# Combining the experts' rows in the last stage: VectorE alone, or ScalarE, VectorE and GpSimd in a chain

### What is the reference?

```python
x = x + attention(ctx, ctx, layernorm(x))        # 4 x 1024 tokens of 256 numbers
t = layernorm(x)
gates, idx = top_k(t @ gate_w.T, 2)              # two of eight experts for each token
gates = softmax(gates)
shared = silu(t @ shared_w1.T) @ shared_w2.T     # hidden size 1024
selected = sum over k of gates[k] * expert[idx[k]](t)
out = x + shared + selected
```

### What was edited?

ScalarE multiplies the second expert's rows of a tile by their gates in place, at the end of its work of a beat. VectorE multiplies and adds the first expert's rows (one instruction for each tile), and GpSimd adds the scaled second rows. Four tiles are now taken in each of beats 3 to 10, on ScalarE and VectorE alike. A buffer is free, and a tile combined, when GpSimd has added.

```diff
@@ -218,7 +218,7 @@
             z_done z_hi z_lo rows0 rows1 rows2 rows3 gate_diff gate_exp gate_done mask_ready count_ps places_ready
             empty_ready empty_st scat slot_in slot_ps tok_ready routed_ready outputs_ready offsets_ready tabs0 xt_in0 xt_in1 rows_in0
             rows_in1 h_ps silu_done hi_done lo_done y_ps y_done y_st0 y_st1
-            comb_part comb_done out_st passed""".split()
+            comb_part comb_scaled comb_done out_st passed""".split()
         names += [f"grow_in{i}" for i in range(GROW)]
         sm = {n: sem(n) for n in names}
         raw_in = [sm["raw_in0"], sm["raw_in1"]]
@@ -283,6 +283,13 @@
         def wait_evicted(eng, kind, b=0):
             s_, n_ = evicted(setup_step(kind, b))
             eng.wait_ge(s_, n_)
+
+        BACK = BANKS * (SH1 + ROUTED)
+        PER = -(-NT // (BANKS * SH2 - 6))
+
+        def combined_by(n, first):
+
+            return range(first, min(PER * (n - BACK - 2), NT))
 
         def w1_part(slot_off, s, k, lo, n):
 
@@ -537,6 +544,11 @@
                 if j + 2 < ROUTED:
                     gather_rows(j + 2)
                 scatter_outputs(j)
+            for i in range(NT):
+                pool.wait_ge(sm["comb_part"], i + 1)
+                pool.wait_ge(sm["comb_scaled"], i + 1)
+                pool.tensor_tensor(xres[:, i, :], xres[:, i, :], grow[i % GROW][:, 1, :], ALU.add)\
+                    .then_inc(sm["comb_done"], 1)
 
 
         @block.tensor
@@ -970,9 +982,18 @@
                     for k in beat_banks(n):
                         weight_high(k)
                     squares_before(beat_banks(n))
+                if n == BACK:
+                    act.wait_ge(sm["gate_done"], 1)
+                for i in combined_by(n, scaled[0]):
+                    act.wait_ge(grow_in[i % GROW], 16 * (i // GROW + 1))
+                    act.activation(grow[i % GROW][:, 1, :], grow[i % GROW][:, 1, :], ACT.Copy,
+                                   scale=gates[:, 1, i:i + 1]).then_inc(sm["comb_scaled"], 1)
+                    scaled[0] = i + 1
                 if n == BANKS * SH1 + 2:
                     act.wait_ge(sm["gate_diff"], 1)
                     act.activation(ex, m2, ACT.Exp, scale=1.0 / ROW_SCALE).then_inc(sm["gate_exp"], 1)
+
+            scaled = [0]
 
             def halves(tau, f, o_, i_, q):
 
@@ -1354,7 +1375,7 @@
                 dve.wait_ge(sm["gate_exp"], 1)
                 link(dve.tensor_scalar(den, ex, 1.0, None, ALU.add))
                 link(dve.reciprocal(gates[:, 0, :], den))
-                link(dve.tensor_tensor(gates[:, 1, :], ex, gates[:, 0, :], ALU.mult))
+                dve.tensor_tensor(gates[:, 1, :], ex, gates[:, 0, :], ALU.mult).then_inc(sm["gate_done"], 1)
 
             def route(n):
 
@@ -1386,18 +1407,21 @@
             def combine(i):
 
                 dve.wait_ge(grow_in[i % GROW], 16 * (i // GROW + 1))
-                for k in range(2):
-                    last = dve.scalar_tensor_tensor(out=xres[:, i, :], in0=grow[i % GROW][:, k, :],
-                                                    scalar=gates[:, k, i:i + 1], in1=xres[:, i, :],
-                                                    op0=ALU.mult, op1=ALU.add)
-                    if k == 0:
-                        link(last)
-                last.then_inc(sm["comb_done"], 1)
+                if added[0] > i // 2 >= SH1:
+                    dve.wait_ge(sm["y_done"], ROUTED + i // 2 + 1)
+                dve.scalar_tensor_tensor(out=xres[:, i, :], in0=grow[i % GROW][:, 0, :],
+                                         scalar=gates[:, 0, i:i + 1], in1=xres[:, i, :],
+                                         op0=ALU.mult, op1=ALU.add).then_inc(sm["comb_part"], 1)
+
+            combined, added = [0], [0]
 
             def add_shared(tau):
 
                 i = tiles_of(tau)
                 dve.wait_ge(sm["y_ps"], BANKS * tau + BANKS)
+                added[0] = i // 2 + 1
+                if combined[0] > i:
+                    dve.wait_ge(sm["comb_done"], min(combined[0], i + 2))
                 two = xres[:, i:i + 2, :].rearrange("p a d -> p (a d)")
                 dve.scalar_tensor_tensor(out=two, in0=pY[:, :], scalar=tab[:, 2, 0:1], in1=two,
                                          op0=ALU.mult, op1=ALU.add).then_inc(sm["y_done"], 1)
@@ -1435,9 +1459,6 @@
                                                         op0=ALU.mult, op1=ALU.subtract)
                 last.then_inc(sm["lo_done"], 1)
 
-            BACK = BANKS * (SH1 + ROUTED)
-            PER = -(-NT // (BANKS * SH2 - 4))
-            combined = 0
             for tau in range(NF):
                 for g in range(BANKS):
                     n_ = BANKS * tau + g
@@ -1453,14 +1474,10 @@
                         last_norms(n_)
                         route(n_)
                     after_route(n_)
-                    if n_ - BACK >= 4:
-                        for i in range(combined, min(combined + PER, NT)):
-                            combine(i)
-                        combined = min(combined + PER, NT)
+                    for i in combined_by(n_, combined[0]):
+                        combine(i)
+                        combined[0] = i + 1
             finish(NF - 1)
-            dve.wait_ge(sm["y_done"], NF)
-            for i in range(combined, NT):
-                combine(i)
 
 
 # ---- launch: one core; inputs and outputs as the reference has them ----
```

### What did one profiled run look like?

One profiled execution on the slowest core, in us unless ns is written; L12 is line 12 of the kernel. 1 busy time (PEld: TensorE's weight loads), 2 busy tenths in 40 slices (PEclk: granted clock), 3 DMA queues, 4 the chain that ended last, 5 costly groups with the idle time before them and its releaser, 6 DMA issues.

```text
span 849.5 us, 17776 instructions
## 1 busy us (share of the span) xinstructions
PE 736.0 (87%) x6175; PEld 647.4 (76%) x6175; DVE 394.1 (46%) x914; ACT 439.1 (52%) x778; POOL 277.4 (33%) x338
## 2 busy tenths in 40 slices
PE   4989867875676779793999999999999999999986
PEld 3879767754565669692888888888888888877875
DVE  4556856557573335352433333333333333323397
ACT  2166655544454557661655555555555555545532
POOL 1000233356055247422133333344443344331100
PEclk9897977897798799896999999999999999999989
DMA  9211032241356346602122232233232222221396
GB/s 277 102 51 50 14 95 88 81 149 37 90 110 63 63 63 124 70 10 62 44 77 76 76 79 76 73 82 76 76 76 76 76 76 80 77 64 39 92 341 218
DMA packets 101352, 75.31 MB, mean 89 GB/s; under 512 B 63255, under 2 KB 93976, under 8 KB 101272
## 3 DMA queue, kind: packets, MB, share of 16 engines
q1 hardware_dynamic: 92312, 55.26, 26.5%
q0 software_dynamic: 8960, 18.92, 7.5%
HBM read 42.62 MB, written 17.90 MB: 71 GB/s over the span
## 4 chain that ended last, share of the span: by engine, by line
PE 66%; issue 11%; DMA 10%; DVE 6%; POOL 4%; ACT 1%; SPq 1%; POOLq 0%; ACTq 0%; DVEq 0%
PE bank L746 29%; PE bank L762 28%; DMA work<-ln_rows 6%; DVE xres L1390 2%; PE bank L714 2%; PE bank L693 2%; POOL wts L478 2%; PE bank L675 1%; DMA stage<-in_L_ffn_experts_w_dram 1%; POOL wts L483 1%; SPq L366 1%; PE bank L620 1%; PE bank L608 1%; DMA rout<-in_L_ffn_experts_w_dram 1%; DMA rout<-expert_rows 1%
## 5 line engine op out<-in xcount | busy, mean ns | idle before, releaser
L746 PE MATMUL bank<-work,wts 128*128 128x256 f16 (+1 forms) x2688 | 325.5, 272 | 53.6 <-DMA work<-ln_rows 37.0
L762 PE MATMUL bank<-wts,work 128*128 (+1 forms) x2496 | 317.4, 279 | 21.0 <-DVE xres L1402 13.2
L746 PEld LDWEIGHTS bank<-work,wts 128*128 (+1 forms) x2688 | 256.1, 100 | 91.1 <-DMA work<-ln_rows 38.5
L762 PEld LDWEIGHTS bank<-wts,work 128*128 128x128 f16 x2496 | 247.5, 100 | 57.5 <-issue 14.4
L995 ACT ACTIVATE work<-bank,tab 128x512 f32<-128x512 f32 (+1 forms) x224 | 145.0, 655 | 262.3 <-PE bank L746 260.1
L1426 DVE SCALAR_TENSOR_TENSOR work<-work,tab 128x512 f16<-128x512 f32 x192 | 144.7, 754 | 234.7 <-ACT work L1000 234.0
L1000 ACT ACTIVATE work<-work,tab 128x512 f16<-128x512 f32 (+1 forms) x224 | 153.2, 690 | 6.7
L531 POOL DMA_INDIRECT expert_rows<-stage,yrow x72 | 78.6, 1092 | 235.8 <-DVE stage L1416 185.5
L524 POOL DMA_INDIRECT stage<-ln_rows,tok x72 | 69.9, 970 | 43.3 <-issue 21.3
L496 POOL DMA_INDIRECT slot_rows<-tokf,slot_u x64 | 65.0, 1015 | 32.8 <-issue 26.5
L942 ACT ACTIVATE wts<-bank,wscale 128x512 f16<-128x512 f32 x72 | 48.5, 680 | 46.7 <-DVE wscale L1106 26.5
(11 more groups left out here) (200 smaller groups left out, 525.3 us busy)
## 6 DMA issues: line engine op xcount, KB each, us to landing
stage<-in_L_ffn_experts_w_dram SPq DMA_DIRECT2D x8, 1024.0 KB, 5.7
rout<-in_L_ffn_experts_w_dram SPq DMA_DIRECT2D x8, 1024.0 KB, 5.8
xres<-in_x_dram SPq DMA_DIRECT2D x4, 1024.0 KB, 11.2
ln_rows<-wts SPq DMA_DIRECT2D x32, 128.0 KB, 1.7
rout<-expert_rows SPq DMA_DIRECT2D x16, 256.0 KB, 4.8
stage<-expert_rows SPq DMA_DIRECT2D x16, 256.0 KB, 5.1
out_dram<-xres SPq DMA_DIRECT2D x16, 256.0 KB, 4.8
stage<-ln_rows,tok POOLq DMA_INDIRECT x72, 2.7
```

What stands on the lines that cost most here:

```text
L746: last = pe.matmul(pH[g][:, r * R + at:r * R + at + w], w1_part(part, sw, k, c * P, P), xT[tau % 2][:, sx, k, at:at + w], start=first, sto ...
L762: last = pe.matmul(pY[:, h * D:(h + 1) * D], hring[:, g, sh, r * R + h * P:r * R + (h + 1) * P], w2_part(off[h] if isinstance(off, tuple) ...
```

### How long did it take before?

| | |
|---|---|
| median of 3 runs | 848.34 us (848.16 to 849.73) |
| profiled execution: its time, its span | 851.55 us, 849.5 us |
| busy share of the span: PE, ACT, DVE, POOL | 87%, 52%, 46%, 33% |
| loads of experts' rows | 32 of 256 KB, about 5 us from issue to landing |
| stores of the result | 16 of 256 KB, 4.8 us |
| VectorE's last add of the shared expert | starts at 846.13 us, takes 0.75 us |

### What happened to the run time?

The edit cost 0.71% of the run time.

The changed kernel takes 854.4 us, a median of 20 executions, against 848.25 us for the kernel before, also of 20: a ratio of 1.0071, with a 95% interval of 1.0046 to 1.0097, so about 6 us slower. The profiled execution took 850.29 us with a span of 848.5 us, a microsecond less than the span shown of before, and it must not be read as that. Ahead of the last stage both kernels do the same work, but the first load of experts' rows was issued at 801.17 us in the one profile and at 791.49 us in the other (and at 796.31 to 801.31 us in three experiments). What the change does is read from that load to the end of the span: 849.5 - 801.17 = 48.3 us before, 848.5 - 791.49 = 57.0 us after, 8.7 us more.

What follows compares the result with a forecast made beforehand. VectorE was taken to bound the old last stage, the DMA close behind. Last load at 835 us, then 0.5 + 2.2, 9.2 and 3.4 us, gave 850.3, half clock perhaps 1 to 2 more; predicted 850.2 us, range 846 to 855.

Steps and rivals of the forecast that it cites:

- the direction: Whole run against the kernel before: slower by over 0.2% given 0.47, within 0.2% 0.30, faster by over 0.2% 0.23.
- VectorE's relief: Last stage: 32 of 64 additions leave VectorE, at 0.48 us each 15.4 us, but not a byte is removed.
- the path behind the last load: From beat 10: scaling, SiLU, copy, low part (0.5 + 2.2 us), seven matmul blocks (9.2 us), last add and store (3.4 us).
- when the loads land: Last stage: 11.3 MB of loads and stores from 802 us; last load lands at 832 to 836 us, hardly earlier than before.
- half clock as an extra cost: TensorE, stalling in each beat, may run some last-stage blocks at half clock, for another 1 to 2 us.
- The strongest way to a faster kernel: Freed buffers let DMA hold 380 GB/s from first load; last lands at 832 us, run about 845.5; faster by over 0.2%: 0.23.

### Why the direction was right and the reason only in part

**The main cause.** The diff did two things, and the split over three engines is not the one that decided. It also moved the combining forward: of the last stage's 16 beats (two blocks of 12 matmuls each) four tiles are taken in each of beats 3 to 10 instead of three in each of beats 4 to 14. VectorE works in program order, and its add of the shared expert's output, for which TensorE waits before it begins the next output, then stands behind 8 tiles instead of 3 and behind 24 instead of 15, all of which must first come from DRAM. TensorE waited 16.6 us for that add instead of 7.9, and the stretch from the first load of experts' rows to the end of the span grew by the same 8.7 us, from 48.3 to 57.0. With the work split as in the change but the tiles at their old places the kernel took 842.67 us, a ratio of 0.9951 to the kernel before; with VectorE alone at the new places it took 858.05 us, a ratio of 1.0144. The change as made took 854.4 us, a ratio of 1.0071.

The Trainium skill, in "PSUM — Partial Sum Buffer", section "Engine vs sequencer instructions", says that the queues of ScalarE, VectorE and GpSimd are "strict FIFO". By that an add whose output is ready waits behind every combining instruction ahead of it, and the trace agrees: TensorE's last block of matmuls for the first shared output of the stage ran from 793.98 to 795.45 us, and VectorE added that output at 802.64 us, behind the first eight tiles.

**Right: VectorE's relief is worth little, and the direction.** The prediction took 32 additions, 15.4 us, off VectorE and yet forecast a slower kernel, because no byte fewer is moved. The relief alone, with the old places, brought 2.0 us of the stretch, and by the ratio of the times 0.9 to 7.5 us. The range of 846 to 855 us around the predicted 850.2 held the measured 854.4, but near its upper end: 1.9 us more than before was forecast, about 6 was measured. That the number falls inside is owed to the width of the range, as one term of the sum was too small by 7.7 us (below).

**Half right: the path behind the last load.** The prediction saw that four tiles a beat put waits for loads ahead of ScalarE's SiLU, and hung the end on the last load, in beat 10: behind it one scaling by the gates, SiLU, its float16 copy, VectorE's low part, seven blocks of matmuls, the last add and a store, 15.3 us. In the trace the last tile's scaling begins at 833.01 us and the span ends 15.5 us later, so this term was sized right. But it was another wait that held TensorE. The low part was done at 835.64 us, and the block that needs it began at 835.79, right behind the block ahead of it: from 826.62 us on TensorE worked without a gap. The path that ended last had left the loads earlier, at the tiles just ahead of VectorE's add at 825.73 us. The prediction never named that add, though in the kernel before it was the only wait of TensorE in this stage (7.9 us). The two paths lie only 0.15 us apart: a shorter wait for the add alone could not have ended this run sooner by more than that, as the loads would have to land earlier too. With two transposing loads put later in SyncE's queue the same block began 0.24 us late for the low part, and the path that ended last was the predicted one. The kernel with VectorE alone at the new places has no scaling on ScalarE, and TensorE waited 17.9 us for the add there.

**Wrong: when the loads land.** The prediction put the last load at 832 to 836 us, 31 to 35 us behind the issue of the first one, at rates of 284 to 384 GB/s. It landed 833.0 - 791.5 = 41.5 us behind. This is the term that failed: with the prediction's 835 us the stretch comes to 33.8 + 15.3 = 49.1 us, and 41.5 + 15.5 = 57.0 were measured. From 808 to 816 us the DMA engines moved only 169 and 181 GB/s. SyncE issues all loads and stores in one order, and its queue stood still for 4.2 us for TensorE's hidden layer of beat 7 and then spent 2.5 us on two transposing loads of TensorE's rows, with the next load behind them. With these two later in the queue, by four tiles, the second wait of TensorE fell from 9.86 to 4.78 us and the stretch from 57.0 to 52.8 us. That is the loop that the sum missed: a late add makes TensorE late, a late TensorE holds the loads, and late loads hold the next add.

**Wrong: half clock as an extra cost.** The granted clock was 0.50, the 1.2 GHz level, from 804 to 808 us, behind a wait of 6.76 us, and two blocks of 12 matmuls took 2.72 and 2.76 us there instead of 1.47. The prediction added 1 to 2 us for that. The kernel before pays as much: its five blocks of this kind in the stage (2.72, 2.76, 1.84, 1.90, 2.75) are 4.6 us over 1.47 each, those of the changed kernel (2.72, 2.76, 1.61, 2.72, 1.59) 4.1 us.

**The strongest way to a faster kernel did not come.** By this rival the freed buffers let the DMA engines hold 380 GB/s from the first load on. They moved 369 to 383 GB/s in four windows of 4 us and fell to 169 and 181 in two others.

**What stays open.** Of the 10.7 us by which the new places lengthen the stretch of the split kernel (46.3 to 57.0), 4.2 us go with the place of the transposing loads in the queue. How the other 6.5 us divide between starting a beat earlier and taking four tiles instead of three was not tried. The 8.7 us in the stage also lie a little above what the ratio of the times gives (3.9 to 8.2 us); each stretch was seen once. And the first load is not issued at quite the same point of TensorE's work: counted from the start of the block of matmuls that TensorE was in just then (800.36 us in the kernel before, 791.36 in the changed one), the stretches are 49.1 and 57.1 us, 8.0 us apart.

### What carries over to other kernels?

When a diff splits work and also moves it, cost the moves by themselves: list for each engine what now stands ahead of the one instruction that another engine waits for, with the transfers that those instructions need. Waits in one queue feed one another here, so a schedule that takes more tiles per beat than the DMA engines deliver should keep the critical add, and the loads that the tensor engine needs, ahead of the bulk. Three tiles a beat did so here (46.3 us instead of 57.0); moving only the add ahead was not tried. And compare two profiles from a common event, not by their spans: here the span fell by 1 us while the stage grew by 8.7.

### What did the runs show of the hardware?

VectorE and GpSimd slow each other down when both add from SBUF. VectorE's combining instruction took 482 ns in the kernel before; in the changed kernel, where GpSimd adds too, the same form took 694 and 731 ns in the mean. GpSimd's add took 825 and 918 ns in the mean there, and 0.72 us in the pairs below. Two pairs on the timelines of the changed kernel, VectorE and then GpSimd:

```profile
816.26 0.48 DVE L1412 SCALAR_TENSOR_TENSOR xres<-rout,gates,xres 128x256 f32<-128x256 f32 x1 [3.77 <-DMA rout<-expert_rows]
816.96 0.96 DVE L1412 SCALAR_TENSOR_TENSOR xres<-rout,gates,xres 128x256 f32<-128x256 f32 x1 [0.21 <-DMA rout<-expert_rows]
```

```profile
816.91 0.72 POOL L550 TENSOR_TENSOR xres<-xres,rout 128x256 f32<-128x256 f32 x1 [3.84 <-ACT rout L989]
817.99 0.72 POOL L550 TENSOR_TENSOR xres<-xres,rout 128x256 f32<-128x256 f32 x1 [0.36 <-DVE xres L1412]
```

The first VectorE instruction has GpSimd idle and takes 0.48 us; the second begins 0.05 us behind a GpSimd add and takes 0.96. Over 32 instructions that is 32 x (0.712 - 0.482) = 7.4 us, so half of the 15.4 us that the split took off VectorE came back. The Trainium skill, in "SBUF — State Buffer", section "SBUF: two separate sides", says that the two engines share one pair of ports as an exclusive lock, taken by a VectorE instruction with two SBUF inputs against a GpSimd one that reads SBUF. The doubled instruction agrees with that. It isn't the cause of the loss, since the kernel with the work split in the same way, but the tiles at their old places, has the same adds and is faster than the kernel before (842.67 us).
